# Reordering the SBUF allocations and reading x0r by DMA from a DRAM scratch in a fused embedding, CIN and tower kernel

## What was changed

Two things. The SBUF tensors are allocated in another order: small ones first, padded by an unused `gap`, then the operands of the matmuls, so that these start at multiples of 512 bytes. And x0r is made by TensorE and ScalarE for the first group alone; for every later group the sync engine reads it, element by element, from the DRAM scratch, four DMAs a group, after the next group's stores and loads and once the grams of the group two back are made. The waits follow: consumers of x0r wait for the DMAs' semaphore, and the store that overwrites `rows[g]` waits until x0r of the tile before has been read from it.

```diff
@@ -59,8 +59,6 @@
 SUM_X1_AT = (3, 4)
-TURN_X0R_AT = {1: (0, 5), 2: (4, 5), 3: (8, 5), 0: (12, 5)}
-COPY_X0R_AT = {1: (0, 6), 2: (4, 6), 3: (8, 6), 0: (12, 6)}
@@ -76,14 +74,6 @@
-def turn_x0r_at(g, first):
-    return (2, 5) if first and g == 1 else TURN_X0R_AT[g]
-
-
-def copy_x0r_at(g, first):
-    return (2, 6) if first and g == 1 else COPY_X0R_AT[g]
-
-
 def unit_fields(u):
@@ -104,34 +94,34 @@
-        eye = sb("eye", [128, 128])
-        mask = sb("mask", [128, SLOT_B])
-
-        W0 = sb("W0", [PAIR_ROWS, CHUNKS, CROSS])
-        W0h = sb("W0h", [PAIR_ROWS, SPLIT, CROSS], F32R)
-        W0l = sb("W0l", [PAIR_ROWS, SPLIT, CROSS], F32R)
-        W1h = sb("W1h", [128, FIELDS * CROSS], F32R)
-        W1l = sb("W1l", [128, FIELDS * CROSS], F32R)
-        W2 = sb("W2", [128, FIELDS, CROSS])
         BT1 = sb("BT1", [128, HID1 // 128])
...
         WT3 = sb("WT3", [128, HID2 // 128])
-
-        all_ids = sb("all_ids", [128, TILES * GROUPS, TAKES], I32)
+        mask = sb("mask", [128, SLOT_B])
         base = sb("base", [128, TAKES], I32)
         idx = sb("idx", [128, GROUPS, TAKES], I32)
-        emb = sb("emb", [128, 2, TAKES, DIM])
-        rows = nc.dram_tensor("rows", (GROUPS, STORED_ROWS, GROUP_COLS), F32).ap()
-        x0r = sb("x0r", [128, 2, SLOTS_G, FIELDS + 1])
+        sb("gap", [128, 8])
+
+        W1h = sb("W1h", [128, FIELDS * CROSS], F32R)
+        W1l = sb("W1l", [128, FIELDS * CROSS], F32R)
+        x1h = sb("x1h", [128, 2, GROUP_COLS], F32R)
+        x1l = sb("x1l", [128, 2, GROUP_COLS], F32R)
+        W0h = sb("W0h", [PAIR_ROWS, SPLIT, CROSS], F32R)
+        W0l = sb("W0l", [PAIR_ROWS, SPLIT, CROSS], F32R)
         pairs_h = sb("pairs_h", [128, SPLIT, GROUP_COLS], F32R)
         pairs_l = sb("pairs_l", [128, SPLIT, GROUP_COLS], F32R)
-        x1h = sb("x1h", [128, 2, GROUP_COLS], F32R)
-        x1l = sb("x1l", [128, 2, GROUP_COLS], F32R)
-        scaled = sb("scaled", [128, 2, PAIRS, CROSS, 2])
+        W0 = sb("W0", [PAIR_ROWS, CHUNKS, CROSS])
+        eye = sb("eye", [128, 128])
+        W2 = sb("W2", [128, FIELDS, CROSS])
+        gram = sb("gram", [128, FIELDS + 1, TILE_B])
         x2 = sb("x2", [128, X2_RING, CROSS])
         spread = sb("spread", [128, SPREAD_RING, FIELDS + 1, SLOT_B])
-        gram = sb("gram", [128, FIELDS + 1, TILE_B])
+        scaled = sb("scaled", [128, 2, PAIRS, CROSS, 2])
         S = sb("S", [128, 3, BATCH])
+        all_ids = sb("all_ids", [128, TILES * GROUPS, TAKES], I32)
+        emb = sb("emb", [128, 2, TAKES, DIM])
+        x0r = sb("x0r", [128, 2, SLOTS_G, FIELDS + 1])
+        rows = nc.dram_tensor("rows", (GROUPS, STORED_ROWS, GROUP_COLS), F32).ap()
@@ -199,6 +189,7 @@
         x0r_copied = sem("x0r_copied")
+        x0r_in = [sem("x0r_in0"), sem("x0r_in1")]
         first_products = sem("first_products")
@@ -242,6 +233,11 @@
+        def x0r_ready(t, g):
+            if isinstance(t, int) and t == 0 and g == 0:
+                return x0r_copied, 1
+            return x0r_in[g % 2], (t * (GROUPS // 2) + g // 2 + g % 2) * SLOTS_G * 16
+
         def rows_gathered(t, g):
@@ -309,26 +305,45 @@
                     sp.wait_ge(pairs_used, (n - 1) * CHUNKS)
-                    sp.wait_ge(x0r_turned, n - 1)
+                    if isinstance(n, int) and n == 2:
+                        sp.wait_ge(x0r_turned, 1)
                 sp.wait_ge(stored, (n + 1) * STORES * 16)
...
+            def x0r_group(t, g):
+
+                n = t * GROUPS + g
+                if not (isinstance(n, int) and n < 2):
+                    sp.wait_ge(gram_made, (n - 1) * SLOTS_G)
+                for j in range(SLOTS_G):
+                    sp.dma_start(x0r[:, g % 2, j, 0:FIELDS],
+                                 rows[g, 0:FIELDS, j * ROWS:(j + 1) * ROWS].rearrange("f r -> r f"),
+                                 allow_slow_non_contiguous=True
+                                 ).then_inc(x0r_in[g % 2], 16)
+
             def body(t, first, left):
                 for g in range(GROUPS):
+                    if not first:
+                        sp.wait_ge(*x0r_ready(t - 1, g))
                     store_group(t, g)
                     shift_group(t, g)
+                    if g:
+                        if not first or g > 1:
+                            x0r_group(t, g - 1)
+                    elif not first:
+                        x0r_group(t - 1, GROUPS - 1)
                     if first and g == 3:
...
             tiles(sp, body)
+            x0r_group(TILES - 1, GROUPS - 1)
             sp.wait_ge(pairs_used, TILES * GROUPS * CHUNKS)
-            sp.wait_ge(x0r_turned, TILES * GROUPS)
             for dst, src in ((WT1_raw[:], wt1), (WT1d3_raw, wt1d), (dense3_raw[:], dense_t),
@@ -396,7 +411,7 @@
-                    pool.wait_ge(x0r_copied, t * GROUPS + g + 1)
+                    pool.wait_ge(*x0r_ready(t, g))
@@ -411,7 +426,6 @@
                         pool.wait_ge(pairs_used, TILES * GROUPS * CHUNKS)
-                        pool.wait_ge(x0r_turned, TILES * GROUPS)
                         pool.wait_ge(x1_low, 2 * TILES * GROUPS)
@@ -485,16 +499,10 @@
-            def copy_x0r(t, g):
-                n = t * GROUPS + g
-                act.wait_ge(x0r_turned, n + 1)
-                if isinstance(n, int) and n < 2:
-                    act.wait_ge(ones_set, 1)
-                else:
-
-                    act.wait_ge(vector_scaled, (n - 1) * SLOTS_G * NV)
-                    act.wait_ge(spread_made, (n - 1) * SLOTS_G)
-                nc.scalar.activation(x0r[:, g % 2, :, 0:FIELDS],
+            def copy_x0r():
+                act.wait_ge(x0r_turned, 1)
+                act.wait_ge(ones_set, 1)
+                nc.scalar.activation(x0r[:, 0, :, 0:FIELDS],
                                      misc_ps[:, 0:SLOTS_G * FIELDS].rearrange("p (j f) -> p j f", f=FIELDS),
@@ -534,14 +542,14 @@
                 base_dma(act, 0, i, first_base_in)
-            copy_x0r(0, 0)
+            copy_x0r()
             high_x1(0, 0)
...
                     if j == 0:
-                        act.wait_ge(x0r_copied, t * GROUPS + g + 1)
+                        act.wait_ge(*x0r_ready(t, g))
@@ -552,12 +560,6 @@
                                 copy_gram(t - 1, slot)
-                        for gn in range(GROUPS):
-                            if gn == 0 and not left:
-                                continue
-                            tn = t if gn else t + 1
-                            if copy_x0r_at(gn, first) == (i, u):
-                                copy_x0r(tn, gn)
                         if HIGH_X1_AT == (j, u) and (g + 1 < GROUPS or left):
@@ -697,7 +699,7 @@
                     if j == 0:
-                        dve.wait_ge(x0r_copied, t * GROUPS + g + 1)
+                        dve.wait_ge(*x0r_ready(t, g))
                     before = not (first and i == 0)
@@ -751,20 +753,11 @@
         def _(pe):
-            def ready_x0r(t, g):
-                n = t * GROUPS + g
-                if isinstance(n, int) and n == 0:
-                    pe.wait_ge(first_base_in, PER_CHUNK * 16)
-                else:
-                    pe.wait_ge(*group_in(t, g))
-                    pe.wait_ge(x0r_copied, n)
-                if g == 2 and not (isinstance(t, int) and t == 0):
-                    pe.wait_ge(s3_copied, 2 * t)
-
-            def turn_x0r(g):
+            def turn_x0r():
+                pe.wait_ge(first_base_in, PER_CHUNK * 16)
                 for j in range(SLOTS_G):
                     mm = nc.tensor.transpose(misc_ps[:, j * FIELDS:(j + 1) * FIELDS],
-                                             shifted[0:FIELDS, g % 2, 0, j * ROWS:(j + 1) * ROWS],
+                                             shifted[0:FIELDS, 0, 0, j * ROWS:(j + 1) * ROWS],
                                              eye[0:FIELDS, 0:FIELDS])
@@ -825,12 +818,10 @@
                     pe.wait_ge(w1_in, 32)
-                    if isinstance(t, int) and t == TILES - 1:
-
-                        pe.wait_ge(x0r_copied, TILES * GROUPS)
+                    if isinstance(t, int) and t == 0:
+                        pe.wait_ge(x0r_copied, 1)
+                    else:
                         pe.wait_ge(s3_copied, 2 * t)
-                    else:
-                        pe.wait_ge(x0r_copied, (t + 1) * GROUPS + 2)
                 for f in fields:
@@ -847,8 +838,7 @@
             keep_warm(168)
-            ready_x0r(0, 0)
-            turn_x0r(0)
+            turn_x0r()
             pe.wait_ge(w0_summed, 1)
@@ -856,18 +846,12 @@
                     for u in range(UNITS):
-                        for gn in range(GROUPS):
-                            if turn_x0r_at(gn, first) == (i, u) and (gn or left):
-                                ready_x0r(t if gn else t + 1, gn)
                         unit(t, i, u)
...
                                 gram_slot(t - 1, slot)
-                        for gn in range(GROUPS):
-                            if turn_x0r_at(gn, first) == (i, u) and (gn or left):
```

(1 more changed line is left out.)

## The computation

```python
e = stack([tbl_f[ids[:, f]] for f in range(39)], axis=1)      # 1024 x 39 x 16, float32
x0 = xk = e
for W in (f0, f1, f2):                                        # (39*39, 128), (128*39, 128), (128*39, 128)
    z = einsum('bfd,bgd->bfgd', x0, xk).reshape(b, f * g, d)
    xk = einsum('bpd,pm->bmd', z, W)
    outs.append(xk)
h = concatenate([concatenate(outs, axis=1).sum(-1), dense_ctx], axis=1)   # 1024 x 400
h = relu(h @ W_top1 + b_top1)
h = relu(h @ W_top2 + b_top2)
y = h @ W_top3
```

## Baseline

| | before |
|---|---|
| median of 3 runs, us | 1303.5 (1300.73 to 1304.8) |
| the profiled execution, us | 1301.06 |
| its span, us | 1299.2 |
| granted TensorE clock, share of 2.4 GHz | 0.998 |
| TensorE busy with matmuls | 1271.1 us, 98% |
| VectorE busy | 1016.4 us, 78% |
| ScalarE busy | 1016.8 us, 78% |
| GpSimd busy | 920.2 us, 71% |
| DMA packets, all queues | 161932, of them 139706 under 512 B |
| the sync engine's DMA queue, share of 16 DMA engines | 22.9% |

### One profiled run, no edit

One profiled execution on the slowest core, in us unless ns is written; L12 is line 12 of the kernel. 1 busy time (PEld: TensorE's weight loads), 2 busy tenths in 40 slices (PEclk: granted clock), 3 DMA queues, 4 the chain that ended last, 5 costly groups with the idle time before them and its releaser, 6 DMA issues. The chain is left out here.

```text
span 1299.2 us, 21325 instructions
## 1 busy us (share of the span) xinstructions
PE 1271.1 (98%) x5748; PEld 995.5 (77%) x5748; DVE 1016.4 (78%) x769; ACT 1016.8 (78%) x3667; POOL 920.2 (71%) x962
## 2 busy tenths in 40 slices
PE   6899999999999999999999999999999999999998
PEld 6567778777787777877787777877778777877777
DVE  2578986789878887789867898788877898678991
ACT  1578886788878888788877888788887888678951
POOL 7688988788848887588866888488875888552200
PEclk9999999999999999999999999999999999999999
DMA  6515332223322222123220232312212222200100
GB/s 184 137 11 149 70 69 70 65 70 71 70 68 41 66 65 47 61 70 70 70 69 2 70 69 70 68 41 64 67 47 61 70 70 70 68 1 1 40 17 1
DMA packets 161932, 80.91 MB, mean 62 GB/s; under 512 B 139706, under 2 KB 146208, under 8 KB 161600
## 3 DMA queue, kind: packets, MB, share of 16 engines
q1 hardware_dynamic: 151460, 77.31, 22.9%
q0 software_dynamic: 10240, 2.58, 2.4%
q10 hardware_dynamic: 156, 0.24, 0.1%
HBM read 71.89 MB, written 8.20 MB: 62 GB/s over the span
## 5 line engine op out<-in xcount | busy, mean ns | idle before, releaser
L516 ACT ACTIVATE scaled<-ring,x0r 128x128 f32<-128x128 f32 x3456 | 961.9, 442 | 210.6 <-PE ring L811 202.1
L674 DVE TENSOR_REDUCE x<-scaled 128x64 f32<-128x2560 f32 x256 | 719.0, 2809 | 0.1
L807 PE MATMUL ring<-W1h,x1h 128*128 128x512 f32 (+1 forms) x1280 | 574.7, 449 | 6.5 <-DVE scaled L657 3.8
L811 PE MATMUL ring<-W1h,x1l 128*128 128x512 f32 (+1 forms) x1280 | 498.2, 389 | 0.0
L808 PE MATMUL ring<-W1l,x1h 128*128 128x512 f32 (+1 forms) x1280 | 497.5, 389 | 0.0
L657 DVE TENSOR_TENSOR scaled<-ring,x0r 128x512 f32<-128x512 f32 x384 | 263.9, 687 | 225.6 <-PE ring L811 219.8
L365 POOL DMA_INDIRECT emb<-in_tables,idx x320 | 310.1, 969 | 79.9 <-issue 74.2
L807 PEld LDWEIGHTS ring<-W1h,x1h 128*128 128x128 f32 x1280 | 240.9, 188 | 88.9 <-issue 21.4
L374 POOL TENSOR_TENSOR shifted<-shifted 117x512 f32<-117x512 f32 (+1 forms) x217 | 280.8, 1295 | 13.0 <-DMA shifted<-rows 11.6
L808 PEld LDWEIGHTS ring<-W1l,x1h 128*128 128x128 f32 x1280 | 241.8, 189 | 61.2 <-issue 20.7
L811 PEld LDWEIGHTS ring<-W1h,x1l 128*128 128x128 f32 x1280 | 240.7, 188 | 53.4 <-DVE x1l L637 0.4
(11 more groups left out here) (75 smaller groups left out, 448.5 us busy)
## 6 DMA issues: line engine op xcount, KB each, us to landing
shifted<-rows SPq DMA_DIRECT2D x64, 468.0 KB
shifted<-rows SPq DMA_DIRECT2D x32, 702.0 KB
shifted<-rows SPq DMA_DIRECT2D x93, 78.0 KB
rows<-emb SPq DMA_DIRECT2D x96, 72.0 KB
emb<-in_tables,idx POOLq DMA_INDIRECT x320
W<-in_w SPq DMA_DIRECT2D x2, 2496.0 KB, 13.0
WT_raw<-in_wt SPq DMA_DIRECT2D x1, 768.0 KB, 4.5
rows<-emb SPq DMA_DIRECT2D x32, 18.0 KB
```

Source lines behind the costliest of these rows:

```text
L516: last = nc.scalar.activation(scaled[:, i % 2, pair, :, j2], ring[u % RING][:, (f - a) * CROSS:(f - a + 1) * CROSS], ACT.Copy, scale=x0r[: ...
L674: nc.vector.tensor_reduce(x2[:, i % X2_RING, cols], scaled[:, i % 2, :, cols, :].rearrange("p q m j -> p m q j"), AX.XY, ALU.add).then_inc ...
L807: nc.tensor.matmul(dst, x1h[:, g % 2, c], W1h[:, w], start=True, stop=False)
L811: nc.tensor.matmul(dst, x1l[:, g % 2, c], W1h[:, w], start=False, stop=True).then_inc(unit_made, 1)
```

## Timing with the edit

The edit saved 1.2% of the run time.

| | before | after |
|---|---|---|
| median, us | 1303.1 (4 runs) | 1287.85 (1285.3 to 1288.41, 4 runs) |
| ratio, 95% interval | | 0.988 [0.986, 0.9901] |
| span of the profiled execution, us | 1299.2 | 1286.6 |
| a steady group of 4 slots, us | 35.90 | 35.10 |
| its first slot; its other three, us | 9.95; 25.95 | 9.38; 25.72 |

The kernel is 15.25 us faster, 1.2%. The lengths of slots and groups are distances between the starts of their first matmuls in the timeline; "steady" is the mean over the groups from the sixth to the 28th, without the first of each tile, which also carry the third layer. The mean step is over all steps under 0.25 us between two such matmuls.

What follows compares the result with a forecast made beforehand. TensorE was taken to bound every stage, with x0r's DMAs hidden: 31 groups of transposes at 0.57 us give 17.7 us, and 1303.5 - 17.7 = 1285.8. Likeliest 1286 us, range 1200 to 1400.

Steps and rivals of the forecast that it cites:

- TensorE bounds the kernel, and one group of transposes costs it 0.57 us, 17.7 us in all: TensorE's queue: removing 31 groups of four transposes at 0.57 us each takes 17.7 us off the time.
- x0r takes 16 us to read and has 26 us, so it hides: Each later group: x0r's DMA reading takes 16 us within about 2.7 slots of 9.6 us, 26 us, so costs nothing.
- A small piece costs 13 ns of a DMA engine: x0r's DMAs: each 4-byte piece priced like gathered 64-byte pieces, 13 ns of one engine; 19,968 pieces a group.
- The strongest way to slower: x0r's DMAs: at 30 ns a piece x0r takes 37 us, lands about 12 us late in 30 groups; some 1650 us.
- The addresses may give 77 us: 512-column matmuls: if old start addresses cause 0.233 instead of 0.213 us, some 3,800 give back about 77 us; chance 0.2.

## Review

### Why the prediction was right, and which terms made it so

The main cause: the kernel is bound by TensorE, and the change takes work off its queue. In a steady group (four slots of 128 columns, once the first tile is through) it removes 0.56 us of transposes, 31 x 0.56 = 17.4 us in all, and the new allocations, run alone, were worth 8.5 us through a shorter step between matmuls. Some 12 us come back where x0r lands late in the first tile. That makes 17.4 + 8.5 - 12 = 13.9 us of the 15.25 measured. The kernel went from 1303.1 to 1287.85 us, where 1286 was forecast. That close agreement is partly luck, since two terms that were not in the sum, the shorter step and the late x0r, largely cancel.

- *TensorE bounds the kernel, and one group of transposes costs it 0.57 us, 17.7 us in all.* Right. With x0r by DMA and the old addresses, the first slot of a steady group went from 9.95 to 9.39 us, 0.56 us less. But this half of the change alone gave only 6.7 us (1295.82 against 1302.53), mainly because the second to fourth groups of the first tile (the first 128 samples) took 119.2 us together there, against 109.2 us before.
- *x0r takes 16 us to read and has 26 us, so it hides.* It hides in steady groups, but both terms were mis-sized, and that it hides is luck too. The reading takes 22.5 us from the first issue to the landing (585.6 to 608.1 us), and the time from issue to the start of the group is 607.1 - 585.6 = 21.5 us. A slot was taken as 9.6 us, a mean that counts 8 us ahead of the second layer and the longer slots with the third layer; the last three slots of a steady group take 9.54, 8.82 and 7.36 us. x0r lands about 1 us after TensorE has begun the group, and only the five PSUM banks that TensorE fills ahead keep it going (the buffers that hold the results until ScalarE and VectorE scale them by x0r). With 18% more elements read per group the kernel took 1339 us in one run, 51 us more, which shows that the spare time is a few microseconds at most.
- *A small piece costs 13 ns of a DMA engine.* It costs 8.3: of 16 DMA engines, the sync engine's queue had 22.9% before and 48.3% after, so it took 0.483 x 16 x 1286.6 - 0.229 x 16 x 1299.2 = 5183 us more of engine time for 772,452 - 151,460 = 620,992 packets more. The packet records of the trace say nearly the same, 8.6 ns on average for a 4-byte packet of this queue. The 13 ns came from gathers of 64-byte rows, but their queue on the page before, `q0 software_dynamic: 10240, 2.58, 2.4%`, has 252 bytes to a packet, so this was not the price of one small packet. By 8.3 ns alone, a group's 19,968 pieces would take 10.4 us on 16 engines. The engines were busy for only 0.29 to 0.77 of the time while x0r was read, so they did not set the 22.5 us, and pricing the reading by their time was the step that failed. The sync engine was occupied for 15 us with the issue of the four DMAs, and with 20 of the 39 columns both that and the landing fell to about half (6.5 us to issue; 6.1 instead of 12.3 us from issue to landing of one DMA). What holds the pace per element was not taken apart. The Trainium skill, "DMA: Bandwidth & Descriptors", section "Rules for kernel authors", says that a strided last dimension "Lowers to one descriptor per element"; the trace agrees, with 620,992 packets more for 31 x 19,968 = 619,008 elements.
- *Missing from the sum: the first tile.* There x0r of the third group was issued 17.2 us before the group, behind stores that had waited 16.2 us for gathered rows, and landed about 10.6 us after the group's start; TensorE stood still for 6.5 us. The second, third and fourth groups took 119.0 us together; with only 20 of 39 columns read they took 106.9, and the whole kernel 7.6 us less than with the change (1280.21 us). The granted clock was 0.55 and 0.77 in the two windows of 5 us around and after the restart, which made the stop dearer than the wait.
- *The strongest way to slower, a late x0r in each group, 1650 us.* Its mechanism is real, as the first tile and the run with 18% more elements show; its condition, 30 ns for a piece, was not met. That 4-byte pieces appear nowhere in the trace before holds for its views only: its packet records have 5,267 of them on the sync engine's queue, at 8.9 ns on average.
- *The addresses may give 77 us, chance 0.2.* The direction was right, the size was not, and the mechanism assumed (a start off a multiple of 512 bytes costs the full 9% between 0.233 and 0.213 us) fell. The new allocations alone gave 8.5 us (1293.99 against 1302.53): the mean step from one 512-column matmul of the second layer to the next went from 0.2332 to 0.2301 us, nowhere near 0.213. With every tensor moved 32 bytes further the step stayed short (0.2298 us), and no two places 32 bytes apart can both be multiples of 512, so that is not the condition. With W1h and W1l alone, the operands that these matmuls stream, moved 32 bytes back, it was long again (0.2328 us, 1293.51 us). So the place of these two matters. What about it, their own address or their distance from another operand, is open.

The two halves measured apart, the new allocations and x0r by DMA, add up: 8.5 + 6.7 = 15.2 us, each known to about 2 us.

### What to carry to other kernels

When a transfer is to hide behind compute, size both sides at the place where it matters: the time from issue to landing of the whole transfer (not the engines' cost of its pieces), and the shortest window it gets, the first passes of a loop included. A transfer that just fits in the steady state stops the pipeline wherever its issue comes later, here behind stores that wait for something else in the same queue. The spare time can be measured by adding a little to the transfer. When a change has two parts, run each alone: here they were worth about the same, and the forecast's sum had only one of them.

### What the runs showed of the hardware that was not expected

- A 4-byte element read from DRAM into SBUF costs a DMA engine about as much as a 64-byte store: 8.3 ns by the share of the queue and 8.6 ns on average by the packet records, where the stores of the kernel before have 10.5 ns by a window and 10.0 ns on average by the packet records. Yet 19,968 such elements took 22.5 us to land with the 16 engines 0.29 to 0.77 busy, and the time to land went with the number of elements (12.3 us for a DMA of 4,992, 6.1 us for one of 2,560).
- The step between 512-column float32r matmuls, with the same instructions at a granted clock of 1.00, depends on where the moving operand lies in SBUF, by itself or against other tensors. Twelve steps in one stretch took 2.72 us in three kernels with W1h where the change puts it or 32 bytes further (the addresses alone, all tensors shifted, and the change: 634.19 - 631.47), and 2.80 us with W1h and W1l 32 bytes back.
